# Cached weight loads on GpSimd's queue instead of SyncE's, and an x buffer of eight tiles instead of four

## The diff under test

XB and XT get eight slots instead of four. The load of x tile t now waits for the transposes of tile t-8 and for the landing of the load t-4, where it waited for the transposes of tile t-4. In the second half the loads of cached weights go from SyncE's queue to GpSimd's, in stage 1 and in the big stages; their explicit gates go, since the handoff between stages already makes GpSimd wait for the same events.

```diff
-    XB = EA(nc.sbuf_tensor("XB", [128, 4 * E], BF16))
-    XT = EA(nc.sbuf_tensor("XT", [128, 4 * E], BF16))
+    XB = EA(nc.sbuf_tensor("XB", [128, 8 * E], BF16))
+    XT = EA(nc.sbuf_tensor("XT", [128, 8 * E], BF16))
...
+            if t_i >= 8:
+                w('g', 't', xtp[t_i - 8])
             if t_i >= 4:
-                w('g', 't', xtp[t_i - 4])
-            em('g', lambda g, t_i=t_i, r4=r4: g.dma_start(
-                out=XB[:, r4 * E:(r4 + 1) * E],
-                in_=x[t_i * 128:(t_i + 1) * 128, :]).then_inc(SGP[r4], 16))
+                w('g', f'g{rs}', xb_dma[t_i - 4])
+            em('g', lambda g, t_i=t_i, r8=r8, rs=rs: g.dma_start(
+                out=XB[:, r8 * E:(r8 + 1) * E],
+                in_=x[t_i * 128:(t_i + 1) * 128, :]).then_inc(SGP[rs], 16))
...
-            if t_i >= 4:
-                w('s', 't', kvq[t_i - 4])
+            if t_i >= 8:
+                w('s', 't', kvq[t_i - 8])
...
     # emit_stage1, h == 1
                 if oc >= 2:
-                    w('y', 't', mmv[(oc - 2, 1)])
-                else:
-                    w('y', 't', ygate)
-                    w('y', f'w{ro}', ent_w[ro])
-                em('y', lambda s_, oc=oc, ro=ro: s_.dma_start(
+                    w('g', 't', mmv[(oc - 2, 1)])
+                em('g', lambda g, oc=oc, ro=ro: g.dma_start(
                     out=WTB[:, ro * 2048:(ro + 1) * 2048],
-                    in_=wt12[oc]).then_inc(SR[ro], 16))
+                    in_=wt12[oc]).then_inc(SGP[ro], 16))
...
     # emit_big_stage, h == 1
                 if oc >= 2:
-                    w('y', 't', mmv[(oc - 2, 3)])
-                else:
-                    w('y', 't', ygate)
-                    w('y', f'w{so}', ent_w[so])
-                em('y', lambda s_, oc=oc, so=so, cache=cache: s_.dma_start(
+                    w('g', 't', mmv[(oc - 2, 3)])
+                em('g', lambda g, oc=oc, so=so, cache=cache: g.dma_start(
                     out=WTB[:, so * H:(so + 1) * H],
-                    in_=cache[oc]).then_inc(SR[so], 16))
+                    in_=cache[oc]).then_inc(SGP[so], 16))
```

More of the change, by code:

```diff
@@ L90, in build @@
     SYL = [EE(nc.semaphore("SYL0")), EE(nc.semaphore("SYL1"))]
-    SR = [EE(nc.semaphore("SR0")), EE(nc.semaphore("SR1"))]
     SYS = [EE(nc.semaphore("SYS0")), EE(nc.semaphore("SYS1"))]
@@ L106, in build @@
     SEM = {"l": SL, "g0": SGP[0], "g1": SGP[1], "g2": SGP[2], "g3": SGP[3],
-           "r0": SR[0], "r1": SR[1],
            "y0": SYL[0], "y1": SYL[1],
@@ L158, in build @@
     QENG = {"l": "g", "g0": "g", "g1": "g", "g2": "g", "g3": "g",
-            "r0": "y", "r1": "y",
             "y0": "y", "y1": "y",
@@ L248, in build @@
         if t_i < NT:
-            r4 = t_i % 4
+            r8 = t_i % 8
+            rs = t_i % 4
             r2 = t_i % 2
+            if t_i >= 8:
+                w('g', 't', xtp[t_i - 8])
             if t_i >= 4:
-                w('g', 't', xtp[t_i - 4])
-            em('g', lambda g, t_i=t_i, r4=r4: g.dma_start(
-                out=XB[:, r4 * E:(r4 + 1) * E],
-                in_=x[t_i * 128:(t_i + 1) * 128, :]).then_inc(SGP[r4], 16))
-            xb_dma[t_i] = inc(f'g{r4}', 16)
-            w('t', f'g{r4}', xb_dma[t_i])
+                w('g', f'g{rs}', xb_dma[t_i - 4])
+            em('g', lambda g, t_i=t_i, r8=r8, rs=rs: g.dma_start(
+                out=XB[:, r8 * E:(r8 + 1) * E],
+                in_=x[t_i * 128:(t_i + 1) * 128, :]).then_inc(SGP[rs], 16))
+            xb_dma[t_i] = inc(f'g{rs}', 16)
+            w('t', f'g{rs}', xb_dma[t_i])
             if t_i >= 2:
@@ L260, in build @@
             for c in range(EC):
-                em('t', lambda t, r2=r2, r4=r4, c=c: fi(t.transpose(
+                em('t', lambda t, r2=r2, r8=r8, c=c: fi(t.transpose(
                     PT[r2][:, c * 128:(c + 1) * 128],
-                    XB[:, r4 * E + c * 128: r4 * E + (c + 1) * 128], IDB[:]),
+                    XB[:, r8 * E + c * 128: r8 * E + (c + 1) * 128], IDB[:]),
                     c == EC - 1))
@@ L266, in build @@
             w('s', 't', xtp[t_i])
-            if t_i >= 4:
-                w('s', 't', kvq[t_i - 4])
-            em('s', lambda s, r2=r2, r4=r4: s.copy(
-                XT[:, r4 * E:(r4 + 1) * E], PT[r2][:, 0:1024]).then_inc(SS, 1))
+            if t_i >= 8:
+                w('s', 't', kvq[t_i - 8])
+            em('s', lambda s, r2=r2, r8=r8: s.copy(
+                XT[:, r8 * E:(r8 + 1) * E], PT[r2][:, 0:1024]).then_inc(SS, 1))
             xte[t_i] = inc('s')
@@ L274, in build @@
             rj = tj % 4
+            rx = tj % 8
             W_ = 192 if tj < OT else 128
@@ L279, in build @@
             for c in range(EC):
-                em('t', lambda t, rj=rj, c=c, W_=W_: fi(t.matmul(
+                em('t', lambda t, rj=rj, rx=rx, c=c, W_=W_: fi(t.matmul(
                     KVQP[rj][:, 0:W_],
-                    XT[:, rj * E + c * 128: rj * E + (c + 1) * 128],
+                    XT[:, rx * E + c * 128: rx * E + (c + 1) * 128],
                     KVQT[:, c * 192: c * 192 + W_],
@@ L455, in emit_b3, with emit_stage1 @@
         return C['s']
-    def emit_stage1(h, hook=None, ygate=0):
-        ent_w = {0: C['w0'], 1: C['w1']}
+    def emit_stage1(h, hook=None):
         wdma = {}; wtp = {}; wte = {}; wte_lo = {}; mmv = {}; sil = {}; hv = {}; cw = {}
@@ L507, in emit_stage1 @@
                 if oc >= 2:
-                    w('y', 't', mmv[(oc - 2, 1)])
-                else:
-                    w('y', 't', ygate)
-                    w('y', f'w{ro}', ent_w[ro])
-                em('y', lambda s_, oc=oc, ro=ro: s_.dma_start(
+                    w('g', 't', mmv[(oc - 2, 1)])
+                em('g', lambda g, oc=oc, ro=ro: g.dma_start(
                     out=WTB[:, ro * 2048:(ro + 1) * 2048],
-                    in_=wt12[oc]).then_inc(SR[ro], 16))
-                wdma[oc] = inc(f'r{ro}', 16)
+                    in_=wt12[oc]).then_inc(SGP[ro], 16))
+                wdma[oc] = inc(f'g{ro}', 16)
             for g_i in range(2):
@@ L522, in emit_stage1 @@
                     else:
-                        w('t', f'r{ro}', wdma[oc])
+                        w('t', f'g{ro}', wdma[oc])
                 if s_ >= 2:
@@ L554, in emit_stage1, with emit_big_stage @@
         return wtp.get(HC - 1, C['t'])
-    def emit_big_stage(wsrc, scl, src_buf, dst_buf, nout, func, cache, h, ygate=0):
-        ent_w = {0: C['w0'], 1: C['w1']}
+    def emit_big_stage(wsrc, scl, src_buf, dst_buf, nout, func, cache, h):
         wdma = {}; wtp = {}; wte = {}; mmv = {}; gel = {}; cw = {}; rdv = {}
@@ L573, in emit_big_stage @@
                 if oc >= 2:
-                    w('y', 't', mmv[(oc - 2, 3)])
-                else:
-                    w('y', 't', ygate)
-                    w('y', f'w{so}', ent_w[so])
-                em('y', lambda s_, oc=oc, so=so, cache=cache: s_.dma_start(
+                    w('g', 't', mmv[(oc - 2, 3)])
+                em('g', lambda g, oc=oc, so=so, cache=cache: g.dma_start(
                     out=WTB[:, so * H:(so + 1) * H],
-                    in_=cache[oc]).then_inc(SR[so], 16))
-                rdv[oc] = inc(f'r{so}', 16)
+                    in_=cache[oc]).then_inc(SGP[so], 16))
+                rdv[oc] = inc(f'g{so}', 16)
             def emit_tp(b):
@@ L618, in emit_mm @@
                 elif b == 0:
-                    w('t', f'r{so}', rdv[oc])
+                    w('t', f'g{so}', rdv[oc])
                 if b == 0 and oc >= 2:
@@ L747, in build @@
             fstep0 = make_final_ln(0)
-            g1_ = emit_stage1(1, hook=lambda oc: fstep0(oc // 4) if oc % 4 == 0 else None,
-                              ygate=pre_b3_gate)
+            g1_ = emit_stage1(1, hook=lambda oc: fstep0(oc // 4) if oc % 4 == 0 else None)
         light_handoff(g1_)
-        g2_ = emit_big_stage(h1, SCH1, HB, GB, HC, AF.Gelu, h1t, h, ygate=g1_)
+        g2_ = emit_big_stage(h1, SCH1, HB, GB, HC, AF.Gelu, h1t, h)
         light_handoff(g2_)
-        g3_ = emit_big_stage(h2, SCH2, GB, HB, HC, AF.Gelu, h2t, h, ygate=g2_)
+        g3_ = emit_big_stage(h2, SCH2, GB, HB, HC, AF.Gelu, h2t, h)
         light_handoff(g3_)
-        g4_ = emit_big_stage(w3, SC3, HB, GB, EC, AF.Copy, w3t, h, ygate=g3_)
+        g4_ = emit_big_stage(w3, SC3, HB, GB, EC, AF.Copy, w3t, h)
         if h == 0:
```

## The computation

```python
def attn(x, wq, wk, wv, wo):                  # x [1, 16384, 1024], D = 64
    Q, K, V = x @ wq.T, x @ wk.T, x @ wv.T
    energy = einsum('bnd,bne->bde', K, V)     # sum over all tokens
    return (Q @ energy) * sqrt(3.0 / D) @ wo.T

def ffn(x):                                   # w1, w2 [4096,1024]; h1, h2 [4096,4096]; w3 [1024,4096]
    h = silu((x @ w1.T) * s1) * ((x @ w2.T) * s2)
    h = gelu((h @ h1.T) * sh1)
    h = gelu((h @ h2.T) * sh2)
    return (h @ w3.T) * s3

x = layernorm(x + attn(x))
x = layernorm(x + ffn(x))
```

## Baseline

| what | us |
|---|---|
| median of the timed runs | 3420.26 (3416.87 to 3423.65) |
| the profiled execution | 3416.99 |
| its span on the slowest core | 3415.4 |
| spans of the eight cores | 3407.0 to 3415.4 |
| TensorE matmul busy | 2866.4 (84%) |
| TensorE weight load busy | 1449.1 (42%) |
| VectorE busy | 429.9 (13%) |
| ScalarE busy | 556.9 (16%) |
| GpSimd busy | 186.8 (5%) |

### Profiler output for the unedited kernel

One profiled execution on the slowest core, in us unless ns is written; L12 is line 12 of the kernel. 1 busy time (PEld: TensorE's weight loads), 2 busy tenths in 40 slices (PEclk: granted clock), 3 DMA queues, 4 the chain that ended last, 5 costly groups with the idle time before them and its releaser, 6 DMA issues.

```text
span 3415.4 us, 40447 instructions; the slowest of 8 cores (3407.0 to 3415.4 us)
## 1 busy us (share of the span) xinstructions
PE 2866.4 (84%) x16601; PEld 1449.1 (42%) x16601; DVE 429.9 (13%) x801; ACT 556.9 (16%) x662; POOL 186.8 (5%) x356
## 2 busy tenths in 40 slices
PE   5772688899999999999998177779999999999990
PEld 4661344444444444444444033334444444444440
DVE  1112111111111111111111321110000000000002
ACT  4552333200000000000000222220000000000002
POOL 2220011000000000000000000000000000000000
PEclk9985899999999999999999588889999999999995
DMA  7993455466555556566654311222222212222212
GB/s 110 143 142 97 102 111 110 103 126 136 128 126 128 130 119 136 128 126 128 127 122 121 105 62 68 74 68 87 74 74 81 80 62 78 83 74 74 74 56 92
DMA packets 89169, 347.15 MB, mean 102 GB/s; under 512 B 10904, under 2 KB 10976, under 8 KB 70560
## 3 DMA queue, kind: packets, MB, share of 16 engines
q0 software_dynamic: 49824, 126.45, 25.6%
q1 hardware_dynamic: 24192, 125.84, 10.5%
q10 hardware_dynamic: 14976, 92.28, 6.6%
HBM read 361.83 MB, written 109.05 MB: 138 GB/s over the span
## 4 chain that ended last, share of the span: by engine, by line
PE 76%; DMA 5%; DVE 4%; ACT 3%; issue 2%; SPq 0%; DVEq 0%; ACTq 0%; POOL 0%; POOLq 0%
PE PA L628 29%; PE PB L628 29%; PE PA L528 4%; PE PA L536 3%; PE PT L592 3%; PE PB L536 3%; PE PB L528 3%; DMA X1R<-x 2%; DVE WTB L603 1%; DMA WTB<-wt 1%; ACT WTB L492 1%; DMA X1R<-x1s 1%; DVE X1F L375 1%; ACT TS L346 1%; DVE X1F L700 1%
## 5 line engine op out<-in xcount | busy, mean ns | idle before, releaser
L628 PE MATMUL PA<-HB,WTB 128*128 128x512 bf16 x2560 | 567.9, 382 | 11.7 <-DMA WTB<-h1t 6.0
L628 PE MATMUL PB<-HB,WTB 128*128 128x512 bf16 x2560 | 562.3, 379 | 0.0
L628 PE MATMUL PA<-GB,WTB 128*128 128x512 bf16 x2048 | 452.7, 381 | 6.0 <-DMA WTB<-h2t 6.0
L628 PE MATMUL PB<-GB,WTB 128*128 128x512 bf16 x2048 | 449.9, 379 | 0.0
L628 PEld LDWEIGHTS PA<-HB,WTB 128*128 128x128 bf16 x2560 | 250.2, 98 | 308.9 <-issue 20.0
L628 PEld LDWEIGHTS PB<-HB,WTB 128*128 128x128 bf16 x2560 | 248.9, 98 | 292.5
L603 DVE COPY WTB<-PT 128x1024 bf16<-128x1024 bf16 x288 | 192.5, 689 | 991.6 <-PE PT L592 991.5
L628 PEld LDWEIGHTS PA<-GB,WTB 128*128 128x128 bf16 x2048 | 199.8, 98 | 242.4 <-issue 10.2
L628 PEld LDWEIGHTS PB<-GB,WTB 128*128 128x128 bf16 x2048 | 199.0, 98 | 234.1
L528 PE MATMUL PA<-X1T,WTB 128*128 128x512 bf16 x512 | 135.7, 413 | 156.5 <-DMA WTB<-wt 106.0
L592 PE MATMUL PT<-IDB,WSB 128*128 128x128 bf16 x2304 | 165.7, 220 | 55.5 <-DVE WTB L603 43.7
(11 more groups left out here) (112 smaller groups left out, 1315.4 us busy)
## 6 DMA issues: line engine op xcount, KB each, us to landing
WSB<-h POOLq DMA_DIRECT2D x128, 512.0 KB, 6.0
XB<-x POOLq DMA_DIRECT2D x128, 256.0 KB, 5.8
h1t<-WTB ACTq DMA_DIRECT2D x32, 1024.0 KB, 8.3
h2t<-WTB ACTq DMA_DIRECT2D x32, 1024.0 KB, 8.4
WTB<-h1t SPq DMA_DIRECT2D x32, 1024.0 KB, 4.8
WTB<-h2t SPq DMA_DIRECT2D x32, 1024.0 KB, 4.8
WSB<-w POOLq DMA_DIRECT2D x64, 256.0 KB, 5.6
wt<-WTB ACTq DMA_DIRECT2D x32, 512.0 KB, 6.1
```

The lines of the kernel that those rows point to most:

```text
L628: first=first, last=last, src_buf=src_buf: fi(t.matmul(PP[rp][:, g_i * 512:(g_i + 1) * 512], WTB[:, so * H + b * 1024 + j * 128: so * H + ...
```

## Timing with the edit

New time over old: 0.9638, so faster.

The changed kernel takes 3297.7 us where the kernel before takes 3421.5 us: a ratio of 0.9638, 95% interval 0.9626 to 0.9649, or 124 us less. In some runs of every kernel one die ran at a lower clock; all times are medians of the other runs, and every trace is read on a core whose die was not slowed. The profiled execution has a span of 3293.9 us, 121.5 us less than before.

| stretch | before | after | gained |
|---|---|---|---|
| start to the transposes of the first hook (second half, stage 1) | 1950.50 | 1934.50 | 16.0 |
| from there to the first matmul of the next stage (2310.76, 2186.27) | 360.26 | 251.77 | 108.5 |
| from there to the end | 1104.64 | 1107.63 | -3.0 |
| sum | 3415.4 | 3293.9 | 121.5 |

What follows compares the result with a forecast made beforehand. The prediction took the order of one DMA queue, SyncE's, to bound the kernel where the change matters most: weight loads stood behind a LayerNorm's result and store. Sum: 3420 - 109 - 5 + 3 = 3309 us, range 3285 to 3348 us.

Steps and rivals of the forecast that it cites:

- The gain at the hooks: Second half, first feed-forward stage: loads no longer behind the LayerNorm save 13.6 us at each of eight hooks, 109 us.
- a wait of some 2.3 us: At each hook the block ends about 2090.4, but the next, needing Silu and the product behind the LayerNorm, starts at 2092.7.
- The slow restart: After the idle wait at a hook, the first 16 matmuls took 6.17 us, not 3.46; 2.7 us of each hook's saving.
- the eight-deep x buffer: Eight slots for the x loads attack 61.8 us of TensorE's waits; given 5 us, since at most four loads stay in flight.
- the DMA engines are already nine tenths busy there: During the x loads: a reason given for crediting the deeper buffer with only 5 us of 61.8 us of waits.
- The doubt about loads issued by GpSimd: Stage-1 weight loads might land too slowly (nearest row 5.6 us against 6.9 us); 1 us too much per block returns about 25 us.
- The loss of 3 us in the big stages: Loads there have 13.8 us to land, so the move costs nothing except perhaps 1 us at each of three stage starts.

## Review

### Why the prediction was right, and where a term was off

The main cause of the gain is the place of a wait in a DMA queue. Eight times in the second half's first feed-forward stage a hook runs a step of the final LayerNorm between two weight blocks. SyncE's program held there, in this order, the wait for a LayerNorm, the store of its result, and the load of the next weights. The load needed nothing of the LayerNorm, but could not be issued before it, and eight times TensorE idled for 13 us. Moving the loads to GpSimd alone took the kernel from 3423.9 to 3319.0 us. Leaving them on SyncE and moving only the store behind the next block's load gave 3319.5 us. Putting the LayerNorm's wait into GpSimd's queue brought the changed kernel from 3297.7 back to 3414.0 us, with 125.0 us of waits for the weights where the kernel before had 106.0. What stands ahead of the loads is thus worth about 105 us; once nothing of the LayerNorm does, the engine that issues them makes no measurable difference (3319.0 against 3319.5 us).

The Trainium skill, in "DMA: Bandwidth & Descriptors", section "Anatomy of one DMA — SWDGE (gpsimd) path", says that DMA engines do not wait on semaphores, and that any such wait happens in the issuing sequencer before dispatch. The traces agree: before, the load was issued at 2091.95, behind a LayerNorm that ended at 2091.4, though its buffer had been free since about 2076.

- **The gain at the hooks was forecast at 109 us (13.6 us each), and is 108.5 us in the trace.** A hook follows the one before it after 30.74 us instead of 44.57 us. The reasoning that a wait of some 2.3 us would stay, because Silu and the product stand behind the LayerNorm on ScalarE and VectorE, held as well: 17.6 us in seven waits.
- **The slow restart was part of the forecast (2.7 us a hook, 21.6 us in all), and the stage's matmuls took 20.1 us less busy time.** After 13.2 us of idling the granted clock was 0.55 during the restart; after the wait of 2.5 us that is left in the changed kernel it was 1.00 at the hook that was read this way. "TensorE: Matmul & The Clock Gate" of the Trainium skill, section "What's actually happening", describes two levels, 1.2 and 2.4 GHz, with the lower as the idle state; the restart's 0.55, close to half, agrees.
- **The mis-sized term is the eight-deep x buffer: 5 us forecast, 16 us in the trace, about 20 us in the times (3319.0 against 3297.7 us).** The step that failed was "the DMA engines are already nine tenths busy there", taken to mean that little is left. A digit 9 stands for 90% or more and does not show a ceiling: over the same 180 us of x loads the share went from 0.98 to 1.04, and the rate from 143 to 153 GB/s; on the eight cores the rate was 143 to 147 GB/s before and 153 to 159 after. What limited the loads before was that a load waited for the transposes of the tile four back: of GpSimd's 179.4 us of idling ahead of them, 161.5 us (67.0 + 47.9 + 46.6) ended with TensorE, where after the change 104.9 of 163.0 us ended with the landing of an earlier load. An estimate from the traces: before, 128 loads started within 237.5 us, one per 1.87 us, and landed in 5.8 us at the median, so that about 3.1 were under way; after, one per 1.73 us and 6.3 us, about 3.6. Four was the limit in both, and the change only came closer to it. TensorE gained 9.8 us of waits for x and 7.5 us of busy time at a higher granted clock (0.93 against 0.91); the forecast counted waits alone. With the copies' buffer back at four slots the kernel still took 3300.9 us, so the loads' buffer carries this gain.
- **The doubt about loads issued by GpSimd did not come true.** They were feared to take 5.6 us or more, by the row of a casting load. The stage-1 loads do not cast, and landed in 3.6 us at the median, inside a block of 6.9 us. In the big stages 1024 KB landed in 5.1 us, inside 13.8 us.
- **The loss of 3 us in the big stages came, but not as argued, so that its size is luck.** The forecast gave each of three stage starts 1 us more of waiting for the first weights. These three waits stayed at 17.6 us in sum. The matmuls of these stages were busy for some 2.4 us longer (1003.2 against 1000.8 us); one trace of each cannot tell whether that is more than chance.

So the time came out 11 us below the forecast of 3309 us. In the trace the x buffer gave 11 us more than forecast (16 against 5), and the other terms came out within a microsecond.

### What to carry to other kernels

A DMA queue is a program: a wait for a result that a store needs holds up every load behind it, so ask of each load what stands ahead of it in its issuer's program, not only what it depends on. Before moving such a load to another engine, see whether the store can go a place or two later; here both cures gave the same time. When judging a deeper buffer, work out how many transfers are really under way (landing time over issue interval) instead of reading a busy share near 1 as a limit.

### What was not expected of the hardware

- The DMA engines' busy share rose from 0.98 to 1.04 and their rate by 7% (143 to 153 GB/s) with about half a transfer more under way on average, while one load's landing went from 5.8 to 6.3 us. A share near 1 still left room, and one of 1.04 shows that this measure does not end at 1.
- After waits of nearly the same length the clock did not always do the same. In the changed kernel the first eight matmuls behind each of the 56 waits of 2.5 us (seven on each of eight cores) took 1.89 us, the time at full clock. In the kernel before with only its store moved behind the next block's load, they took 2.30 to 3.36 us behind four of 56 such waits. Behind one of the four, of 2.52 us, the clock was granted at 0.67 over the next 5.1 us:

```profile
2001.60:2006.70 5.10, 5.10 (x16) 1.96 (x17) 0.49 (x1) 0.00 (x0) 0.00 (x0) 0.67 0.51 165
```

- A 512 KB load from GpSimd's queue landed in 3.6 us at the median in the changed kernel, and the longest took 4.8 to 5.8 us on its eight cores. With the wait for the LayerNorm put into that queue, the longest took 7.3 to 8.7 us; there two such loads go out together with a store and a residual load of the same size from SyncE. Which of these held it up is not shown: in the kernel before, where SyncE issued the two weight loads and the residual load was long out, the longest took 5.5 to 6.9 us.
